# Causal attention on eight cores: the mask moved from TensorE to GpSimd, and two of four head quads taken with both query segments in one pass

**Trace summary.** How to read it: one execution, slowest core, us unless ns; L and a number is a source line. 1 busy time by engine, 2 the same in 40 slices (tenths; PEclk the granted TensorE clock), 3 DMA queues, 4 the chain that set the end, 5 groups by cost and what they waited for, 6 DMA issues and landing times.

```text
span 122.9 us, 6332 instructions; the slowest of 8 cores (118.8 to 122.9 us)
## 1 busy us (share of the span) xinstructions
PE 107.1 (87%) x2770; PEld 88.8 (72%) x2770; DVE 90.6 (74%) x287; ACT 69.1 (56%) x151; POOL 42.7 (35%) x104
## 2 busy tenths in 40 slices
PE   3999999699999958888997998988797589999952
PEld 3999698455798736745796786877577479999841
DVE  4789999389898967787998899779474036949600
ACT  4953584553386865555995886779689232120220
POOL 7568192775675200100020020022485805000440
PEclk9999999999999999999999999999999955899995
DMA  2993858767200000000000000000000000000000
GB/s 55 234 287 82 234 157 253 178 198 209 59 5 5 5 3 5 5 5 0 5 5 5 5 0 8 5 8 0 5 5 5 5 0 0 5 0 0 5 21 21
DMA packets 5166, 6.45 MB, mean 52 GB/s; under 512 B 635, under 2 KB 4219, under 8 KB 5139
## 3 DMA queue, kind: packets, MB, share of 16 engines
q1 hardware_dynamic: 4563, 4.74, 13.9%
q0 software_dynamic: 288, 0.79, 2.3%
q10 hardware_dynamic: 288, 0.52, 1.8%
HBM read 1.98 MB, written 0.13 MB: 17 GB/s over the span
## 4 chain that ended last, share of the span: by engine, by line
PE 73%; issue 8%; DVE 5%; DMA 3%; POOL 3%; ACT 2%; SPq 2%; POOLq 0%; ACTq 0%
PE ps L1121 14%; PE ps L1048 14%; PE ps L1079 13%; PE ps L1098 13%; DMA KP<-parts 3%; PE ps L1174 3%; PE ps L1141 3%; PE ps L1084 3%; SPq L742 2%; PE ps L1103 2%; PE ps L1154 2%; PE ps L1189 1%; ACT probs L854 1%; PE ps L1150 1%; PE ps L1135 1%
## 5 line engine op out<-in xcount | busy, mean ns | idle before, releaser
L854 ACT ACTIVATE probs<-ps 128x512 f32<-128x512 f32 (+3 forms) x96 | 40.7, 483 | 13.9 <-PE ps L1103 8.8
L944 DVE TENSOR_REDUCE part_max<-ps 128x1 f32<-128x512 f32 x64 | 40.7, 684 | 8.1 <-PE ps L1084 5.4
L1098 PE MATMUL ps<-QP,KP 128*32 128x256 bf16 (+7 forms) x768 | 33.5, 242 | 1.5 <-issue 0.9
L1079 PE MATMUL ps<-KP,QP 128*32 128x512 bf16 (+1 forms) x320 | 31.9, 360 | 2.8 <-issue 1.7
L1121 PE MATMUL ps<-probs,V 128*9 128x128 f32 (+7 forms) x768 | 32.2, 242 | 2.1 <-ACT probs L854 1.6
L1048 PE MATMUL ps<-ident_b 128*128 128x128 bf16 x370 | 27.0, 236 | 2.0 <-POOL ident_b L767 2.0
L1048 PEld LDWEIGHTS ps<-ident_b 128*128 128x128 bf16 x370 | 25.2, 108 | 3.9 <-POOL ident_b L767 2.0
L1098 PEld LDWEIGHTS ps<-QP,KP 128*32 128x32 bf16 x768 | 21.5, 96 | 4.9 <-ACT probs L854 1.9
L1121 PEld LDWEIGHTS ps<-probs,V 128*9 128x9 f32 x768 | 19.2, 90 | 5.7 <-ACT probs L854 1.8
L1103 PE MATMUL ps<-prob_mask,ident_b 128*32 128x64 bf16 x256 | 16.3, 192 | 1.3 <-issue 1.3
L817 POOL CAST neg_parts<-neg_max 128x4 bf16<-128x4 f32 x8 | 1.5, 187 | 42.2 <-DVE neg_max L952 42.2
(11 more groups left out here) (109 smaller groups left out, 150.6 us busy)
## 6 DMA issues: line engine op xcount, KB each, us to landing
KP<-parts SPq DMA_DIRECT2D x19, 128.0 KB, 3.0
x_sb<-x_keys SPq DMA_DIRECT2D x3, 256.0 KB, 6.5
QP<-parts SPq DMA_DIRECT2D x5, 128.0 KB, 2.7
KP<-parts POOLq DMA_DIRECT2D x5, 128.0 KB, 2.8
wgu_in<-w_gate_up SPq DMA_DIRECT2D x1, 352.0 KB
wa<-w_attn ACTq DMA_DIRECT2D x1, 256.5 KB, 3.9
x_sb<-x_keys ACTq DMA_DIRECT2D x1, 256.0 KB, 6.0
wd_in<-w_down SPq DMA_DIRECT2D x1, 176.0 KB
```

The costliest lines, as they stand in the source:

```text
L854: nc.scalar.activation(probs[:, i % P_RING, 0:n], ps[:, bank_of[step], 0:n], ACT.Exp).then_inc(prob_done, 1)
L944: ins = nc.vector.tensor_reduce(part_max[:, u, r, slot:slot + 1], filled_bank, AX_X, ALU.max)
L1079: mm = pe.matmul(ps[GROUP * h:GROUP * (h + 1), slot, col:col + w], QP[:, 2 * g + k, head, sub * SUB:(sub + 2) * SUB], KP[:, 2 * g + k, k0: ...
L1098: mm = pe.matmul(tile[c:c + GROUP, k * w:(k + 1) * w], KP[:, 2 * g + k, kt * P + c:kt * P + c + GROUP], QP[:, 2 * g + k, :, subs.start * S ...
```

**Timings so far.**

- median of 3 runs: 124.48 us (122.47 to 124.92)
- the profiled execution's own time: 124.78 us
- its span on the slowest core (core 3): 122.9 us
- spans of the eight cores: 118.8 to 122.9 us
- busy on core 3: PE, DVE, ACT, POOL: 107.1, 90.6, 69.1, 42.7 us
- share of the chain that ended last: PE 73%, issue 8%, DVE 5%, DMA 3%

**Reference program.**

```python
def _attention(x, Wq, Wkv, Wo, heads=HEADS, causal=True, eps=EPS):
    ...
    q = q * dh ** (-0.5)
    sim = jnp.einsum('bhid,bhjd->bhij', q, k)
    mask_value = -jnp.finfo(sim.dtype).max
    if causal:
        causal_mask = jnp.triu(jnp.ones((N, N), dtype=bool), 1)
        sim = jnp.where(causal_mask, mask_value, sim)
    m = jax.lax.stop_gradient(jnp.max(sim, axis=-1, keepdims=True))
    e = jnp.exp(sim - m)
    num = jnp.einsum('bhij,bhjd->bhid', e, v)
    den = jnp.sum(e, axis=-1, keepdims=True) + eps
    out = num / den
...
x = x + _L0_attn_ref(_layernorm(x, axis=-1), L0_attn_Wq, L0_attn_Wkv, L0_attn_Wo)
x = x + _L0_ffn_ref(_layernorm(x, axis=-1), L0_ffn_w_gate, L0_ffn_w_up, L0_ffn_w_down)
```

**Modification.** The matmul that added a large negative number to the masked scores is gone; after the exponential, GpSimd's `affine_select` writes zeros over the masked probabilities of the newest 16 queries per head. The unit of the `prob` and `pv` work becomes a run: a quad with one or both segments. Quads 2 and 3 are run once with both segments, between the segment-0 runs of quads 0 and 1 and their segment-1 runs. Where four heads of a run exceed 512 columns (key tiles 0 to 7 of the runs with both segments), a `prob` step holds two heads. The accumulator, its copy and the transposes are up to 256 columns wide. Scores and maxima are still made per unit, in the new order of units. In the diff, the declarations of tiles and semaphores and some of the scheduler's bookkeeping are left out.

```diff
@@ -74,7 +74,8 @@
 DOWN_ROWS = HALF // 2
 DOWN_TILES = INNER // DOWN_ROWS
 
-UNITS = [(s, g) for s in range(SEGS) for g in range(QUADS)]
+RUNS = [((0,), 0), ((0,), 1), ((0, 1), 2), ((0, 1), 3), ((1,), 0), ((1,), 1)]
+UNITS = [(s, g) for segs, g in RUNS for s in segs]
 SETUPS = ("q", *range(CHUNKS))
 SPLIT_ON_VEC = ("q", 0, 1)
 POOL_STEPS = (6, 7, 8)
...
@@ -116,28 +117,39 @@
     return max((k0 + w - 1) // CHUNK for _, k0, w, _, _ in bank)
 
 
-def prob_subs(s, kt):
-
-    return range(max(s * SUBS // SEGS, kt), (s + 1) * SUBS // SEGS)
-
-
-def prob_width(s, kt):
-
-    return SUB * len(prob_subs(s, kt))
-
-
-def key_tiles(s):
-    return (s + 1) * KEY_TILES // SEGS
-
-
-def on_diagonal(s, kt):
-    return kt >= s * KEY_TILES // SEGS
+def prob_subs(run, kt):
+
+    segs = RUNS[run][0]
+    return range(max(segs[0] * SUBS // SEGS, kt), (segs[-1] + 1) * SUBS // SEGS)
+
+
+def prob_width(run, kt):
+
+    return SUB * len(prob_subs(run, kt))
+
+
+def key_tiles(run):
+    return (RUNS[run][0][-1] + 1) * KEY_TILES // SEGS
+
+
+def on_diagonal(run, kt):
+    return kt >= RUNS[run][0][0] * KEY_TILES // SEGS
+
+
+def heads_at_once(run, kt):
+
+    return QUAD if QUAD * prob_width(run, kt) <= CHUNK else QUAD // 2
+
+
+def run_of(s, g):
+    return next(i for i, (segs, quad) in enumerate(RUNS) if quad == g and s in segs)
 
 
 
 
 ENGINES = ("pe", "act", "vec", "pool", "sp", "dma")
 START = {"pe": 6.6, "act": 1.0, "vec": 4.3, "pool": 2.7, "sp": 0.7, "dma": 0.9}
+ISSUE_EACH = 0.016
 LATENCY = 0.2
 SAME_ENGINE = 0.1
 LOAD_LATENCY = 2.2
...
@@ -194,12 +206,13 @@
         u, j = a
         bank = score_banks(UNITS[u][0])[j]
         return ("pe", 0.215 + 0.107 * sum(diag for *_, diag, _ in bank)), ("vec", 0.65)
-    if kind in ("prob", "pv"):
-        u, kt = a
-        n = prob_width(UNITS[u][0], kt)
-        if kind == "pv":
-            return ("pe", 0.01 + n * 0.00167),
-        return ("pe", 0.01 + 4 * n / 2400 + 0.04 * on_diagonal(UNITS[u][0], kt)), ("act", 0.08 + 4 * n / 1200)
+    if kind == "pv":
+        return ("pe", max(QUAD * prob_width(*a) / 2400, 4 * QUAD * ISSUE_EACH)),
+    if kind == "prob":
+        run, kt, _ = a
+        heads, n = heads_at_once(run, kt), prob_width(run, kt)
+        on_pe = ("pe", max(heads * n / 2400, 4 * heads * ISSUE_EACH))
+        return (on_pe, ("act", 0.08 + heads * n / 1200)) + ((("pool", 0.25),) if on_diagonal(run, kt) else ())
     if kind == "quant":
         job, i = a
         by = quant_engine(job, i)
...
+        segs, g = RUNS[a[0]]
         if eng == "pe":
-            return after("max_T", u)
-        i = PROBS.index((u, kt))
-        return after("pv", *PROBS[i - P_RING]) if i >= P_RING else []
+            return [need for s in segs for need in after("max_T", UNITS.index((s, g)))]
+        i = PROBS.index(tuple(a))
+        return after("pv", *PROBS[i - P_RING][:2]) if eng == "act" and i >= P_RING else []
     if kind == "pv":
-        u, kt = a
+        run, kt = a
         c = kt // TILES
-        return (after("prob", u, kt) + after("proj_v", c) + after("counts", c) +
-                (after("acc", u - 1) if kt == 0 and u > 0 else []))
+        return ([need for h in range(0, QUAD, heads_at_once(run, kt)) for need in after("prob", run, kt, h)] +
+                after("proj_v", c) + after("counts", c) + (after("acc", run - 1) if kt == 0 and run > 0 else []))
     if kind == "acc":
-        return after("pv", a[0], key_tiles(UNITS[a[0]][0]) - 1) + ([(("out_T", a[0] - 1), "pe", 0.0)] if a[0] > 0 else [])
+        return after("pv", a[0], key_tiles(a[0]) - 1) + ([(("out_T", a[0] - 1), "pe", 0.0)] if a[0] > 0 else [])
     if kind == "attn_T" and eng == "pe":
...
@@ -312,7 +325,9 @@
 
 
 WARM_STEPS = [(where, i) for where, count in (("start", 64), ("x", 26), ("h", 26)) for i in range(count)]
-PROBS = [(u, kt) for u, (s, _) in enumerate(UNITS) for kt in range(key_tiles(s))]
+PROBS = [(run, kt, h) for run in range(len(RUNS)) for kt in range(key_tiles(run))
+         for h in range(0, QUAD, heads_at_once(run, kt))]
+PRODUCTS_OF = list(dict.fromkeys(p[:2] for p in PROBS))
 
 
 def all_steps():
...
@@ -349,9 +370,9 @@
     if kind in ("max", "max_T"):
         return a[0] + RANK["max"]
     if kind in ("prob", "pv"):
-        return a[0] + a[1] / key_tiles(UNITS[a[0]][0]) - (RANK["pv_lag"] if kind == "pv" else 0)
+        return first_unit(a[0]) + len(RUNS[a[0]][0]) * a[1] / key_tiles(a[0]) - (RANK["pv_lag"] if kind == "pv" else 0)
     if kind in ("acc", "out_T"):
-        return a[0] - 2.0
+        return first_unit(a[0]) - 2.0
     if kind == "quant":
         job, i = a
         if job[0] in ("w", "wd"):
...
@@ -769,13 +789,18 @@
             pool.wait_ge(pool_chain, b)
             nc.gpsimd.affine_select(out=strip_mask[:], in_=strip_mask[:], compare_op=ALU.is_ge, fill=MASKED,
                                     base=CORES - 1, pattern=[[-1, STRIP]], channel_multiplier=CORES).then_inc(consts_ready, 1)
-            pool.wait_ge(pool_chain, c)
-            nc.gpsimd.affine_select(out=prob_mask[:], in_=prob_mask[:], compare_op=ALU.is_ge, fill=MASKED,
-                                    base=CORES - 1, pattern=[[0, QUAD], [CORES, SUB]],
-                                    channel_multiplier=-1).then_inc(consts_ready, 1)
             for step in orders["pool"]:
                 kind, *a = step
-                if kind == "ln_rstd":
+                if kind == "prob":
+
+                    run, kt, _ = a
+                    i, heads, n = prob_no[step], heads_at_once(run, kt), prob_width(run, kt)
+                    newest = probs[:, i % P_RING, 0:heads * n].rearrange("p (h i) -> p h i", h=heads)[:, :, 0:SUB]
+                    pool.wait_ge(prob_done, i + 1)
+                    nc.gpsimd.affine_select(out=newest, in_=newest, compare_op=ALU.is_ge, fill=0.0, base=CORES - 1,
+                                            pattern=[[0, heads], [CORES, SUB]],
+                                            channel_multiplier=-1).then_inc(prob_masked, 1)
+                elif kind == "ln_rstd":
                     k = block_no(a[0])
                     t = block_tiles(a[0])
                     pool.wait_ge(means_done, tiles_until(a[0]))
...
                     act.wait_ge(prob_filled, i + 1)
                     if i >= P_RING:
 
-                        act.wait_ge(pv_done, i - P_RING + 1)
+                        act.wait_ge(pv_done, pv_no["pv", *PROBS[i - P_RING][:2]] + 1)
                     nc.scalar.activation(probs[:, i % P_RING, 0:n], ps[:, bank_of[step], 0:n],
                                          ACT.Exp).then_inc(prob_done, 1)
                 elif kind == "acc":
-                    u = a[0]
-                    act.wait_ge(pv_done, last_pv[u])
-                    if u > 0:
-                        act.wait_ge(shared_filled, filled(("out_T", u - 1)))
-                    nc.scalar.copy(acc_sb[:], ps[:, ACC_BANK, 0:P]).then_inc(acc_drained, 1)
+                    run = a[0]
+                    segs = len(RUNS[run][0])
+                    act.wait_ge(pv_done, last_pv[run])
+                    if run > 0:
+                        act.wait_ge(shared_filled, filled(("out_T", run - 1)))
+                    nc.scalar.copy(acc_sb[:, 0:segs].rearrange("p s i -> p (s i)"),
+                                   ps[:, ACC_BANK, 0:segs * P]).then_inc(acc_drained, 1)
                 elif kind == "part_1":
...
-                    u = a[0]
-                    s, g = UNITS[u]
-                    bank = bank_of[step]
+                    run = a[0]
+                    segs, g = RUNS[run]
+                    bank, n = bank_of[step], len(segs)
                     vec.wait_ge(shared_filled, filled(step))
-                    heads = ps[:, bank, 0:P].rearrange("p (h r) -> p h r", h=QUAD)
-                    nc.vector.tensor_scalar(den[:, u], heads[:, :, DH], DEN_EPS, None, ALU.add).then_inc(den_done, 1)
-                    vec.wait_ge(den_done, u + 1)
-                    nc.vector.reciprocal(rden[:, u], den[:, u]).then_inc(rden_done, 1)
-                    vec.wait_ge(rden_done, u + 1)
-
-                    nc.vector.tensor_tensor(
-                        attn[:, s, g * QUAD * DH:(g + 1) * QUAD * DH].rearrange("p (h d) -> p h d", d=DH),
-                        heads[:, :, 0:DH], rden[:, u].unsqueeze(2).broadcast_to([P, QUAD, DH]),
-                        ALU.mult).then_inc(shared_drained["vec"], 1)
+                    heads = ps[:, bank, 0:n * P].rearrange("p (s h r) -> p s h r", s=n, h=QUAD)
+                    nc.vector.tensor_scalar(den[:, run, 0:n], heads[:, :, :, DH], DEN_EPS, None, ALU.add).then_inc(den_done, 1)
+                    vec.wait_ge(den_done, run + 1)
+                    nc.vector.reciprocal(rden[:, run, 0:n], den[:, run, 0:n]).then_inc(rden_done, 1)
+                    vec.wait_ge(rden_done, run + 1)
+
+                    for i, s in enumerate(segs):
+                        ins = nc.vector.tensor_tensor(
```

(131 more changed lines are left out.)

**Effect.** Change in run time: -6.4%.

The changed kernel takes 115.73 us (median of 4 runs, 114.32 to 117.02) against 124.16 us (122.47 to 124.92): ratio 0.9359, 95% interval 0.9158 to 0.9559, so 8.4 us or 6.4% faster. In the profiled execution the slowest core's span went from 122.9 to 114.0 us, the eight spans from 118.8-122.9 to 111.7-114.0 us, and the granted clock from 0.954-0.981 to 1.00 on every core.

The account below looks back on a forecast made before the run. The prediction took TensorE and VectorE as both near full, VectorE pacing until the maxima ended. Mask 4.1 plus merging 0.9 made 5.0 us, 3.2 reaching the end; less 0.2 for GpSimd, -3.0 us: 121.5 us, range 118.2 to 125.2.

Parts of the forecast that it names:

- The mask, sized at 256 x 16 ns = 4.1 us of TensorE: On TensorE in the attention: removing 256 mask matmuls, spaced 16 ns apart, saves 4.1 us of its time.
- Merging, sized at 0.9 us: On TensorE: merging segments drops 256 matmuls but no columns; only steps under about 64 columns gain, 0.9 us.
- VectorE holds the pace until the maxima are done: Score maxima, to near 85 us: VectorE sets the pace and merged runs wait, so 3.2 of 5.0 us reach the end.
- GpSimd, 0.2 us given back and 0.3 us a select: Between exponential and product: 80 selects, perhaps 0.3 us each; a last one may wait behind a quantizing step, costing 0.2 us.

**Why the prediction was right in direction and too small.**

The forecast was 121.5 us, range 118.2 to 125.2, from 124.5; measured were 115.7 us, below the range, and the attention ended at 92.0 instead of 95.6 us (medians over the cores). Main cause of the gain: TensorE, the engine that set the end of the attention, lost 512 of its 2770 matmuls. Moving the mask to GpSimd took 2.8 us off the span of a core at full clock (117.6 to 114.8 us with the runs and the scheduler's estimates kept), merging the segments of two quads, with the new order of units that goes with it, another 2.8 us (114.8 to 112.0 us); done in the other sequence the two are worth 2.9 and 2.7 us. Together that is 5.5 of the 7.4 us by which the slowest core's span fell (medians 121.3 us over seven runs before, 113.9 us over four after; the first measurement, 124.2 to 115.7 us, has 8.4 us). The rest lies in what slowed single cores before: every core ran below full clock there, and the slowest was 3.8 us behind those with the highest clock (121.3 and 117.5 us); after the change it was 1.9 us behind (113.9 and 112.0 us).

**The mask, sized at 256 x 16 ns = 4.1 us of TensorE: right in kind, somewhat large.** Removed from single-segment runs it gave 2.8 us; 256 matmuls that add zeros, put back with every order kept, cost an estimated 2.5 to 3.5 us, which is 10 to 14 ns each. With the merged runs the same 256 cost only 0.6 us: TensorE's waits for other engines shrank by about 0.9 us, and VectorE's share of the chain that ended last had gone from 5-14% to 52-61% with the change. So the price of a matmul depended on whether TensorE had room around it. The 16 ns had been read off a stretch of narrow products back to back (56 weight loads in 0.88 us), where every matmul counts. On this spacing the Trainium skill, page "TensorE: Matmul & The Clock Gate", section "Wait — 56ns, not 53.3ns?", says that the distance from start to start never falls below about 25 ns; the trace does not agree for these packed narrow tiles, as those 56 loads, one for each matmul, are 16 ns apart. By 25 ns the mask would have been 6.4 us, an estimate from the page's figure and further off than 4.1.

**Merging, sized at 0.9 us: this step failed.** It measured 2.7 to 2.8 us. The estimate counted only steps narrower than 64 columns, and TensorE's busy time from 40 us to the end of the attention fell by about that much: 48.2 us on a core with the mask moved, 47.4 us with the runs merged as well. What it put at nothing were the seams between runs, where TensorE waits for other engines. With the mask moved, merging took these waits from 6.1-6.6 to 4.1-4.6 us per core, nearly all of it in those for the split maxima that GpSimd makes (3.6-4.1 to 1.5-1.7 us); those for the accumulator copies stayed (1.4 and 1.3 us). With the mask still on TensorE merging took the waits from 5.6-7.0 to 2.4-3.3 us, but idle time without a visible cause rose from 0.4-2.7 to 2.6-3.7 us. This is an account from the waits and not a test: no run changed the order of units without merging, so the share of each stays open. In the kernel before, whose order of steps let TensorE idle elsewhere, its waits for other engines came to only 1.1 to 2.9 us per core, so its rows did not show what they were worth.

**"VectorE holds the pace until the maxima are done", which cut 5.0 us to 3.2: this step failed.** Its reading of the end of the maxima, near 85 us, was late: the last score reduction started at 78.9 to 81.2 us on the eight cores. With nothing changed but the estimates in the scheduler, the score maxima ended 8 us earlier (last one at 72.1 instead of 80.4 us), yet the attention ended 1.7 us later and the span stayed (117.5, 117.6 us). In the kernel before, VectorE near 90% busy was not what held the end, and what was taken from TensorE with the mask reached it. In the changed kernel VectorE runs at 9.90 of ten microseconds and takes 52 to 61% of the chain that ended last; with the old estimates in the same kernel it takes only 14 to 27%, at nearly the same span (112.7 and 112.0 us at full clock), so there the two engines are close to equal limits. Uncut, the forecast's 5.0 us is close to the 5.5 us measured on cores at full clock, but by luck: the mask was too large in it and the merging too small.

**GpSimd, 0.2 us given back and 0.3 us a select: about right.** The select takes 247 ns; the last one stood behind a quantizing step and cost TensorE 0.34 us.

**The clock was not in the sum at all: this is the rest of the miss.** Windows past the end of the attention would have shown it: from 97 to 105 us the slowest core ran at 0.61. In seven runs of the kernel before, cores at 0.952 to 0.957 needed 120.3 us and cores at 0.992 or more 117.5 us (medians). After the change 31 of 32 cores stayed at 1.00. What exactly keeps the clock up is open: changing only the order of steps brought 26 of 32 cores to 1.00, and the changed kernel with the old estimates dipped to 0.985 again on most cores at a cost of about 0.8 us.

**The order of steps, which the change also moves through its new duration estimates, was not priced** and turned out to be worth nothing that these runs resolve: with the old estimates the changed kernel has ratio 0.9271 (0.9191 to 0.9351, on another chip), with the new ones 0.9359 (0.9158 to 0.9559); the new estimates alone, on the kernel before, left the median time at 122.9 beside 123.1 us, though its one run with every core at clock 1.00 took 119.65 us.

**What to carry to other kernels.**

Two engines that are both 90% busy need not be two limits: ask which of them waits for the other, and what the waits say when the order changes. After work is taken from the limiting engine, read the chain that ended last again: here it ran mostly through VectorE, and the next 256 matmuls were worth 0.6 us and no longer 2.5 to 3.5. When small instructions are merged, look at the waits at the seams between groups and not only at the time of each instruction; here these waits fell by about 2 us and TensorE's busy time by 0.8. And price the slowest core, not the one in the middle: read the granted clock past the stage that the change touches.

**What the runs showed of the hardware that was not expected.**

TensorE idles for 0.2 to 1.3 us at a time though no other engine that the profile shows holds it up; on core 3 of the kernel before this happens seven times between 40 and 97 us. One of these stalls is in the middle of four mask matmuls with no wait between them (timeline): the second half starts after TensorE had been idle for 1.27 us:

```profile
94.66 0.19 PE L1103 MATMUL ps<-prob_mask,ident_b 128*32 128x64 bf16 x2
...
96.17 0.21 PE L1103 MATMUL ps<-prob_mask,ident_b 128*32 128x64 bf16 x2 [1.27 <-issue]
```

The other cores stall at the same place, by 1.00 to 1.28 us. These stalls sum to 3.9 to 5.2 us per core in the kernel before, 2.6 to 3.7 us with merged runs and the mask on TensorE, and none in the changed kernel. 256 added matmuls brought up to 3.8 us of them back in single-segment runs and nearly none in merged ones (0 on six of eight cores). No transfer of the DMA queue that the profile calls "instruction" (q8) falls into the stall above; in the windows of the DMA view the nearest begin in 93.75 to 94.00 and 97.00 to 97.25 us. But the stalls and these transfers are in step: the transfers come every 3 to 5 us, and after each of the 58 stalls on the eight cores of the kernel before the next transfer begins 0.8 to 2.1 us later. That points to the supply of instructions; no run here isolates it, so the cause stays open.
